# The running maximum of an edge softmax moved from SBUF to a PSUM bank

**Trace summary.** One profiled execution on the slowest core, in us unless ns is written; L12 is line 12 of the kernel. 1 busy time (PEld: TensorE's weight loads), 2 busy tenths in 40 slices (PEclk: granted clock), 3 DMA queues, 4 the chain that ended last, 5 costly groups with the idle time before them and its releaser, 6 DMA issues.

```text
span 6347.2 us, 56660 instructions
## 1 busy us (share of the span) xinstructions
PE 2737.3 (43%) x13477; PEld 1933.7 (30%) x13478; DVE 3694.2 (58%) x4665; ACT 1290.2 (20%) x1247; POOL 4442.8 (70%) x3863
## 2 busy tenths in 40 slices
PE   3540000000000000002677777777777777777776
PEld 1110000000000000001455555555555555555555
DVE  8321111121122122233799998999999899888887
ACT  3440000000000000001222222222222222222322
POOL 0325777777777777756777777777777777777774
PEclk6555555555555555555788998888888888888888
DMA  5890000000000000000000000000000000000000
GB/s 157 274 297 12 7 7 7 7 7 7 7 7 7 7 7 7 7 8 10 10 10 10 10 10 10 12 10 10 10 12 10 12 10 9 12 12 10 12 12 5
DMA packets 143382, 168.16 MB, mean 26 GB/s; under 512 B 74020, under 2 KB 131625, under 8 KB 136856
## 3 DMA queue, kind: packets, MB, share of 16 engines
q0 software_dynamic: 124464, 57.87, 6.5%
q1 hardware_dynamic: 18865, 110.05, 5.3%
q10 hardware_dynamic: 32, 0.01, 0.0%
HBM read 72.16 MB, written 108.57 MB: 28 GB/s over the span
## 4 chain that ended last, share of the span: by engine, by line
DVE 18%; DVEq 16%; PE 12%; issue 5%; ACT 0%; POOL 0%; DMA 0%; ACTq 0%; POOLq 0%
DVEq L1087 6%; PE psS L494 4%; PE psS L489 4%; DVE stage L1040 4%; PE psW L483 3%; DVEq L1048 3%; DVE arena L1040 3%; DVE work L1061 2%; DVE stage L1090 2%; DVEq L1040 1%; DVE work L1004 1%; DVE work L1052 1%; DVE work L666 1%; DVEq L1060 1%; DVEq L212 1%
## 5 line engine op out<-in xcount | busy, mean ns | idle before, releaser
L319 POOL DMA_INDIRECT gath<-h_dram,hidx x1695 | 2234.7, 1318 | 509.3 <-issue 509.0
L319 POOL DMA_INDIRECT gath<-table,blkidx x1695 | 1648.0, 972 | 520.5 <-issue 509.9
L477 PE MATMUL psT<-identb,stage 128*100 128x128 bf16 x2448 | 211.7, 258 | 2425.7 <-POOL stage L373 2406.6
L494 PE MATMUL psS<-stage,ident 128*128 128x256 f32 x3390 | 977.4, 447 | 267.1 <-DVE stage L1090 266.9
L666 DVE TENSOR_TENSOR work<-gath 128x768 f32<-128x768 f32 x50 | 47.9, 958 | 1548.5 <-DMA gath<-table,blkidx 1548.5
L477 PEld LDWEIGHTS psT<-identb,stage 128*100 128x100 bf16 x2448 | 195.8, 158 | 2446.5 <-POOL stage L373 2372.0
L494 PEld LDWEIGHTS psS<-stage,ident 128*128 128x128 f32 x3390 | 738.5, 225 | 459.3 <-DVE stage L1090 335.4
L489 PE MATMUL psS<-arena,ident 128*128 128x256 f32 x3390 | 834.7, 384 | 0.0
L483 PE MATMUL psW<-wst,stage 100*128 100x256 bf16 x3390 | 581.0, 293 | 478.3 <-DVE stage L1040 264.9
L489 PEld LDWEIGHTS psS<-arena,ident 128*128 128x128 f32 x3390 | 608.2, 192 | 71.1
L1040 DVE TENSOR_TENSOR arena<-psW,gath 128x768 f32 (+1 forms) x565 | 519.8, 952 | 165.9 <-DMA gath<-h_dram,hidx 79.8
(11 more groups left out here) (216 smaller groups left out, 2550.7 us busy)
## 6 DMA issues: line engine op xcount, KB each, us to landing
table<-arena SPq DMA_DIRECT2D x50, 1610.0 KB
gath<-table,blkidx POOLq DMA_INDIRECT x1695, 2.3
gath<-h_dram,hidx POOLq DMA_INDIRECT x1695
efp<-in_edge_attr SPq DMA_DIRECT2D x1, 12890.6 KB, 47.1
table<-arena SPq DMA_DIRECT2D x50, 186.9 KB
arena<-first_dram POOLq DMA_DIRECT2D x1, 915.5 KB, 12.6
info<-info_dram POOLq DMA_DIRECT2D x2, 432.0 KB, 6.5
arena<-in_dst,rowi POOLq DMA_INDIRECT x51, 7.4
```

The source lines that it names most:

```text
L319: pool.indirect_dma_start(out=gath[:, q, s, :], out_offset=None, in_=rows, in_offset=bass.IndirectOffsetOnAxis(ap=idx[:, q, s:s + 1].bitca ...
L477: last = nc.tensor.transpose(psTb[0:KE, t % 3, j, 0:GP], efs[:, 8 * t + j, :], identb[0:GP, 0:GP])
L494: nc.tensor.matmul(psS[0:GP, IO:2 * IO], ident[0:GP, 0:GP], prod[:, c0:c0 + IO], start=False, stop=False)
```

**Timings so far.**

| | us |
|---|---|
| Time, median of three runs | 6345.23 |
| Profiled execution, its own time | 6348.87 |
| Span of that profile | 6347.2 |
| VectorE (DVE) busy | 3694.2 (58%) |
| GpSimd (POOL) busy | 4442.8 (70%) |
| TensorE (PE) busy | 2737.3 (43%) |
| ScalarE (ACT) busy | 1290.2 (20%) |

**Task.**

```python
w_m = (efeat @ W_msg + b_msg).reshape(E, in_f, -1)
w_a = (efeat @ W_attn + b_attn).reshape(E, in_f, -1)
h_src = feat[src][:, :, None]
e1 = w_m * h_src
e2 = w_a * h_src
seg_max = jax.ops.segment_max(e2, dst, num_segments=N)
ex = jnp.exp(e2 - seg_max[dst])
denom = jax.ops.segment_sum(ex, dst, num_segments=N)
attn = ex / denom[dst]
ft = jax.ops.segment_sum(e1 * attn, dst, num_segments=N)
return ft.sum(axis=1)
```

**Change tried.**

`mnew` (two halves of 256 floats for each of 128 partitions) no longer lies in the SBUF tensor `work` but in the last of the three banks of `psT`. Every operation that writes or reads `mnew` keeps its place and shape: its clearing, the carry into `mold`, the joining of the maxima, the difference `diff`, and the subtraction in `messages`, which reads it broadcast over three or six edges. The transposes of the second layer and their copies now rotate through two banks instead of three, with the semaphore counts to match. The transposes of the first layer, done long before, keep three.

```diff
         mold, ratio = col256(0), col256(1)
         mred = ratio
         total = col256(2, 2).rearrange("p (a c) -> p a c", a=2)
-        mnew = col256(4, 2).rearrange("p (q c) -> p q c", q=2)
         diff = col256(6, 2).rearrange("p (q c) -> p q c", q=2)
         cfac = col256(8, 2).rearrange("p (q c) -> p q c", q=2)
 
@@ -184,6 +183,7 @@
         psW = ctx.enter_context(nc.psum_tensor("psW", [128, 2, 1024], F32))
         psS = ctx.enter_context(nc.psum_tensor("psS", [128, 512], F32))
         psT = ctx.enter_context(nc.psum_tensor("psT", [128, 12, 128], F32))
+        mnew = psT[0:GP, 8:12, :].rearrange("p (q a) n -> p q (a n)", q=2)
         psTb = psT[:, :, :].rearrange("p a n -> p (a n)").bitcast(BF16).rearrange("p (t s n) -> p t s n", t=3, n=128)
 
         names = ("x_in dst_in edges_in relw_in wts_in wzero pads_ready const var_ready std_ready htan_ready hT_ps hT_sb "
@@ -474,7 +474,7 @@
                 for t in range(S // 8):
                     pe.wait_ge(m["efT_sb"], w * (S // 8) + (t + 1))
                     for j in range(8):
-                        last = nc.tensor.transpose(psTb[0:KE, t % 3, j, 0:GP], efs[:, 8 * t + j, :], identb[0:GP, 0:GP])
+                        last = nc.tensor.transpose(psTb[0:KE, t % 2, j, 0:GP], efs[:, 8 * t + j, :], identb[0:GP, 0:GP])
                     last.then_inc(m["efT_ps"], 1)
 
             def weights(c0, q, h, at0):
@@ -503,7 +503,7 @@
                     _, nh = window(pe, k)
                     nb = blocks(nh)
                     tb, prev = pe.snap(cumb), pe.snap(nhp)
-                    pe.wait_ge(m["efT_sb"], k * (S // 8) + (S // 8 + 3))
+                    pe.wait_ge(m["efT_sb"], k * (S // 8) + (S // 8 + 2))
 
                     for h in range(NHW):
                         if h < MINH:
@@ -610,7 +610,7 @@
             def copies(w, q):
                 for t in range(S // 8):
                     act.wait_ge(m["efT_ps"], w * (S // 8) + (t + 1))
-                    nc.scalar.copy(efT[:, q, 8 * t:8 * t + 8, 0:GP], psTb[0:KE, t % 3, :, 0:GP]).then_inc(m["efT_sb"], 1)
+                    nc.scalar.copy(efT[:, q, 8 * t:8 * t + 8, 0:GP], psTb[0:KE, t % 2, :, 0:GP]).then_inc(m["efT_sb"], 1)
 
             split(0)
             copies(0, 0)
@@ -639,7 +639,7 @@
         def _(dve):
             V = nc.vector
 
-            for name, n in (("tbl_sb", 2), ("l0_math", 2), ("h_free", 2), ("efT_sb", 3), ("w_free", 2), ("q_free", RING),
+            for name, n in (("tbl_sb", 2), ("l0_math", 2), ("h_free", 2), ("efT_sb", 2), ("w_free", 2), ("q_free", RING),
                             ("sum_read", 1)):
                 dve.sem_inc(m[name], n)
             V.memset(relW[:, RO:RO + D], 0.0)
```

**Forecast.** VectorE was taken to set the pace where the change acts, so changes in its length go straight into the end. 3 us of cost against 8 us of gain gave about 6341 us, range 6318 to 6366.

**After the run.** The kernel needs nearly the same time, 0.21% less.

The kernel after takes 6332.5 us (median of 23 runs, 6326.01 to 6337.85); the kernel before, beside it, 6344.45 us (23 runs, 6340.16 to 6354.41). The ratio is 0.9979, with a 95% interval of 0.9972 to 0.9985: about 12 us faster. The profiled execution after has a span of 6330.5 us, 16.7 us less than the one before. The two profiles lie further apart than the medians because the profiled execution before, at 6348.87 us, was 4 us above its median.

The account below looks back on a forecast made before the run.

Parts of the forecast that it names:

- The subtraction keeps its length: VectorE's subtraction of the maximum: stays at 1753 ns with one input in PSUM, judged from a close pair of rows.
- The way to a slower kernel: Broadcast PSUM read costs the subtraction about 60 ns more, 18 us in all, without the carry's gain: 6366 us.
- The cost of writing and reading the maximum in PSUM: Writing the maximum to PSUM and reading it for the difference: under 0.1 us in each of 50 windows, 2 to 4 us.
- The carry's wait and its heir: Carry into the old maximum stops waiting for GpSimd, at most 30 us; the small copy inherits most, 5 us gain kept.
- GpSimd's faster gathers: GpSimd may generate gathers faster during the subtraction with one SBUF input fewer; VectorE hardly waits for them: 3 us gain.
- The shorter ring: Second-layer transposes through two banks: off the path, no cost, since transposes take 0.65 us against 5.58 us for six copies.

**Why the prediction held in its range, and which steps missed.**

The kernel became about 12 us faster (ratio 0.9979); 4 us, to 6341 us, had been forecast as the likeliest, and 6332.5 us lies within the range of 6318 to 6366 us. The direction was right, and the forecast size was a third of the measured one. The likeliest class had been within 0.2%, with 0.48, and faster by more than that had 0.32; the measured 0.21% lies at the border of the two. The forecast rested on VectorE's setting the pace, so that its time goes straight into the end. That held, although VectorE was idle for some 450 us of the second layer (busy for 3009 of its 3457 us). The forecast's own terms, 8 us of gain less 3 us of cost, add up to 5 us and not 4.

**The main cause.** VectorE and GpSimd wait for each other at certain SBUF accesses, and with the maximum in PSUM two of VectorE's operations leave that contest: the carry (the tensor_scalar of 256 elements that makes the old maximum from the last window's) and the subtraction of the maximum from the scores. Behind the carry stands a copy of 16 elements, called the small copy here; its operands stay in SBUF. VectorE's busy time fell by 16.7 us, and so did the span of the profile. Nearly all of it lies at the start of a window. From the start of the carry to the start of the next window's first index operation, the 50 windows took 129.6 us before and 114.7 us after, added up from the two timelines. Two effects make that. Both were seen apart: the first was timed by itself, the second was timed only against a control with an extra copy.

The first is the carry itself. In 39 windows before and 45 after, GpSimd's own subtraction (L369, 1.7 us, a part of the bf16 split) lies over the carry's start. This stretch took 2.43 us on average before and 2.24 us after, 0.2 us less, or 8 to 9 us in all. Before, the carry ended only when GpSimd had ended (1.60 us in one window); after, it runs through in 544 ns, and the small copy behind it waits in its stead. The carry took 411 to 1758 ns with its input in SBUF and 543 to 546 ns with it in PSUM: the shortest became some 130 ns longer, and the wait went. With the carry alone reading PSUM, by a copy that ScalarE made, the kernel was 6 us faster than before (ratio 0.999, 0.9981 to 0.9999). The Trainium skill, SBUF — State Buffer, under "Who interferes with whom", says that a VectorE operation with at most one SBUF input, outside the 2-port modes (which take the ports that VectorE shares with GpSimd), does not contend with GpSimd, and that a single-source copy or tensor_scalar can enter such a mode. The trace agrees with that for the carry.

The second is GpSimd's speed. Gathers that start during the subtraction took 1.43 us before and 0.94 us after, and all 1695 gathers together 82.6 us less. Little of that is on the path, as GpSimd waits 76.2 us longer ahead of its own subtraction. But it comes on time. Before, in 7 windows it came 0.9 us behind the carry's start, so that its whole length fell on the small copy (2.33 to 2.34 us), and the stretch took 3.83 us; after, 2 such windows are left. At 3.83 us against 2.24 to 2.43 us, five windows fewer are worth 7 to 8 us, worked out and not timed. The cause of it was isolated: with only the subtraction reading PSUM the gathers fell to 1262 ns, such windows to 2, and the small copy from 23.4 to 12.5 us, while with only the carry reading PSUM there were 8 such windows and the gathers stayed at 1321 ns. In all, the five traced kernels whose subtraction reads SBUF and that have the small copy at its old place have 7 to 9 such windows, and the three whose subtraction reads PSUM 2 or 3. Against a control with an extra copy by VectorE, the subtraction's operand alone took off 10 us and the carry's alone 7, though with intervals as wide as these effects. So both count; the exact split of the 12 us stays open.

A late window looks like this before, in the timeline:

```profile
4107.02 1.01 POOL L385 DMA_INDIRECT out<-orow,oidx  x1 [0.30 <-issue]
4107.14 0.41 DVE L1029 TENSOR_SCALAR work<-work,keep,keepbig 128x256 f32<-128x256 f32 x1 [1.11 <-issue]
4107.46 2.34 DVE L1030 COPY gx<-xnew 128x16 f32 x1
4108.04 1.72 POOL L369 TENSOR_TENSOR efraw<-efraw,stage 128x768 f32<-128x768 f32 x1
```

The copy starts ahead of GpSimd's subtraction and yet ends with it, at 4109.80 against 4109.76. GpSimd's write of the results (L385) lies ahead of its subtraction in all these windows and ends at 4108.03 here. Whether it holds the copy up to there, or the subtraction does so alone, the trace doesn't tell.

**The subtraction keeps its length.** Forecast from one pair of rows (692 ns with both inputs in SBUF, 688 ns with one in PSUM), and right: 1753 ns before, 1749 ns after. The way to a slower kernel, 60 ns more for each of some 300 broadcast reads, did not happen.

**The cost of writing and reading the maximum in PSUM.** 2 to 4 us had been allowed. The difference went from 426 to 422 ns and the joining of the maxima from about 520 to 530 ns (the two operations of 256 elements on that line took 47.4 us before, and 26.5 and 21.3 us after), in all under 0.5 us. This term was too high.

**The carry's wait and its heir.** It was forecast that the carry saves at most 30 us, that the small copy inherits most, and that 5 us stay. By itself this step was right. With the carry alone reading PSUM, the carry saved 24.5 us (51.7 to 27.2), the small copy grew by 18.8 us (23.4 to 42.2), 5.7 us stayed, and the kernel became 6 us faster. In the whole change the carry saved the same, but the copy grew by only 9.8 us (to 33.2): the rest of the net 14.7 us belongs to the next step. Where GpSimd's subtraction starts 0.2 us ahead of the carry, 0.2 us of the stretch went: in such a window of before, the small copy ended 0.23 us behind GpSimd's subtraction (4039.75 against 4039.52), in one of after 0.04 us. That the copy is the heir was also tested with it moved to another place in the window: with the same added drain in both kernels, the PSUM operands were worth 23 us and not 12.

**GpSimd's faster gathers.** They were counted with 3 us because VectorE hardly waits for gathers. This is the step that failed. Its ground was true (VectorE's waits for them went only from 79.8 to 78.5 us), but a faster GpSimd also changes when its other operation meets VectorE's, and VectorE's wait for that operation lies on the path. With the subtraction alone reading PSUM, VectorE's busy time in the second layer fell by 8.6 us, against the 3 us counted. In time, the carry's 6 us leave about 6 of the 12 us for this step; it was not timed by itself. A part was given back: the running maximum over the blocks, which GpSimd's second subtraction (L373) meets in most windows, rose from 348.8 to 353.7 us. A sign of it stood in the trace before: the small copy with a longest of 2343 ns, where its median is 164.

So the forecast was too slow in two terms, the cost of PSUM and the gathers. That the time still lies in the range is owed to its width: the fast end lay 27 us below the kernel before, and a gain twice as large would have been inside it too.

**The shorter ring.** Forecast to cost nothing, and right: with two banks and nothing else changed the ratio was 1.0003 (0.9994 to 1.0012).

**What to carry to other kernels.**

Where an operation's mean is far above its shortest, look in the timeline for the other engine's operation that ends with it, and then at what stands behind it: a wait for GpSimd passes to the next VectorE operation that needs the same access, and only the work that moves into the wait is gained. An SBUF operand replaced by one in PSUM cost a tensor_tensor nothing here and freed GpSimd; what that frees is worth little as throughput and more as punctuality, which a sum of waits for GpSimd's results doesn't show. With the heir moved too, the kernel was 26 us faster than before and not 12 (ratio 0.9959), and in the profile of it the waits for TensorE's weights had grown by 22.4 us.

**What the runs showed of the hardware.**

A gather's issue on GpSimd took 0.94 us alone and 1.43 to 2.24 us on average when it started during one of VectorE's large tensor_tensors (1536 elements) with both inputs in SBUF: 1.43 us in the subtraction before, 1.97 us in the running maximum, 2.03 and 2.24 us in the multiplication. During a tensor_tensor with one input in PSUM it stayed at 0.94 us. The Trainium skill, SBUF — State Buffer, under "SBUF: two separate sides", states that a VectorE operation with two SBUF inputs holds the shared ports against a GpSimd operation that reads SBUF; the trace agrees, with the indirect DMA's issue as the GpSimd operation. The same page of the Trainium skill infers, under "Who interferes with whom", that a tensor_tensor leaves the generation of DMA descriptors alone; for these indirect DMAs the measurement says otherwise.

VectorE's idle time ahead of the 512-element operation that follows the difference was 1.5 us over 50 windows. With three small operations put between the two it was 12.7 us, and with a drain behind these 22.5 us. By the difference, an estimate, the drain itself cost 9.8 us, or 0.20 us each, and the three operations without it 11.2 us of idle time beside their own length. With a copy of 256 elements and a drain put there, the idle time was 22.5 us too, as much again as the copy's own 20.9 us.
